# Block products of a fused attention and feed-forward kernel: stores and y loads issued by GpSimd, blocks and weights by SyncE in order of need, two mixing units at later tiles

**Profiler page.** How to read it: one execution, slowest core, us unless ns; L and a number is a source line. 1 busy time by engine, 2 the same in 40 slices (tenths; PEclk the granted TensorE clock), 3 DMA queues, 4 the chain that set the end, 5 groups by cost and what they waited for, 6 DMA issues and landing times.

```text
span 977.3 us, 12914 instructions
## 1 busy us (share of the span) xinstructions
PE 902.2 (92%) x4746; PEld 423.8 (43%) x4746; DVE 742.8 (76%) x1099; ACT 392.9 (40%) x403; POOL 143.9 (15%) x95
## 2 busy tenths in 40 slices
PE   0589999999999999999999997999999999579997
PEld 0234444444455456444444443444444444234443
DVE  7988665996899999789898895456796781378673
ACT  2556656998935444223323322022431330042140
POOL 0014322683235810000000000000000000000000
PEclk9999999999999999999999999999999999889999
DMA  7897988898989100254553436473422497542321
GB/s 296 307 323 279 323 284 289 307 325 281 301 280 350 60 1 1 98 194 151 194 192 142 183 140 205 171 287 113 162 89 95 164 343 261 179 137 102 107 86 65
DMA packets 76986, 192.19 MB, mean 197 GB/s; under 512 B 8192, under 2 KB 22528, under 8 KB 75904
## 3 DMA queue, kind: packets, MB, share of 16 engines
q1 hardware_dynamic: 76928, 191.41, 56.0%
HBM read 132.66 MB, written 58.72 MB: 196 GB/s over the span
## 4 chain that ended last, share of the span: by engine, by line
PE 56%; DVE 26%; DMA 8%; ACT 4%; issue 4%; SPq 1%; DVEq 0%; ACTq 0%
PE ps L1539 18%; PE ps L1782 8%; PE ps L1784 8%; PE ps L1783 8%; DVE RX L1371 4%; PE ps L1685 3%; PE ps L1686 3%; PE ps L1687 3%; DMA out_t<-RQ 3%; DMA RC<-in_ctx_t 2%; DVE RX L1374 2%; DVE XY L1010 2%; DVE RX L1359 2%; DVE wst L1203 2%; DVE RQ L1343 1%
## 5 line engine op out<-in xcount | busy, mean ns | idle before, releaser
L1685 PE MATMUL ps<-XY,R 128*128 128x512 f16 x512 | 195.6, 382 | 7.8 <-DVE R L1210 6.0
L1686 PE MATMUL ps<-XY,R 128*128 128x512 f16 x512 | 195.5, 382 | 0.0
L1687 PE MATMUL ps<-XY,R 128*128 128x512 f16 x512 | 195.3, 382 | 0.0
L1782 PE MATMUL ps<-XY,R 128*128 128x512 f16 x448 | 170.6, 381 | 16.9 <-DVE R L1447 16.6
L1783 PE MATMUL ps<-XY,R 128*128 128x512 f16 x448 | 170.6, 381 | 0.0
L1784 PE MATMUL ps<-XY,R 128*128 128x512 f16 x448 | 170.6, 381 | 0.0
L1539 PE MATMUL ps<-R,RQ 128*128 128x512 f16 x512 | 111.6, 379 | 4.4 <-DVE XY L988 4.4
L888 ACT ACTIVATE acc<-acc,rsel,bnst 128x512 f32<-128x512 f32 x32 | 26.0, 814 | 187.1 <-DVE acc L1486 187.1
L1685 PEld LDWEIGHTS ps<-XY,R 128*128 128x128 f16 x512 | 50.5, 99 | 67.7 <-DVE R L1210 6.9
L1539 PEld LDWEIGHTS ps<-R,RQ 128*128 128x128 f16 x512 | 49.7, 98 | 66.2 <-issue 4.0
L1687 PEld LDWEIGHTS ps<-XY,R 128*128 128x128 f16 x512 | 50.4, 98 | 61.3 <-issue 1.7
(11 more groups left out here) (188 smaller groups left out, 1304.6 us busy)
## 6 DMA issues: line engine op xcount, KB each, us to landing
RC<-in_ctx_t SPq DMA_DIRECT2D x64, 512.0 KB, 5.4
XY<-in_x SPq DMA_DIRECT2D x16, 1024.0 KB, 7.8
XY<-in_xT SPq DMA_DIRECT2D x32, 512.0 KB, 7.3
y_kept<-XY SPq DMA_DIRECT2D x32, 512.0 KB, 6.7
RQ<-y_kept SPq DMA_DIRECT2D x64, 256.0 KB, 2.6
out_t<-RQ SPq DMA_DIRECT2D x64, 256.0 KB, 3.6
mixed_rows<-RX SPq DMA_DIRECT2D x16, 1024.0 KB, 4.0
RX<-in_w_t SPq DMA_DIRECT2D x32, 512.0 KB, 5.5
```

Of the source, the lines that this page charges most:

```text
L1685: pe.matmul(acc, w_hi[s][:, k, :], hi, start=(k == 0), stop=False)
L1686: pe.matmul(acc, w_hi[s][:, k, :], lo, start=False, stop=False)
L1687: return pe.matmul(acc, w_lo[s][:, k, :], hi, start=False, stop=(k == NK - 1))
L1782: pe.matmul(acc, p_hi[i][:, k, :], hi, start=(k == 0), stop=False)
```

**Old kernel.**

| | before |
|---|---|
| median of 3 runs | 982.07 us |
| the profiled execution: its own time / its span | 979.1 us / 977.3 us |
| TensorE matmul busy (share of the span) | 902.2 us (92%) |
| VectorE / ScalarE / GpSimd busy | 742.8 / 392.9 / 143.9 us |
| mean granted TensorE clock | 0.981 |
| y load (`RQ<-y_kept`), 256 KB, median from issue to landing | 2.6 us |
| store (`out_t<-RQ`), 256 KB, median from issue to landing | 3.6 us |

**Computes.**

```python
def reference(x, ctx, s1, z1, s2, z2, weight, bias, centroids, assignments):
    # x: 2 x 1024 x 2048, ctx: 2 x 2048 x 2048, weight: 2048 x 2048, centroids: 64 x 2048
    x = x + matmul(fake_quant(layernorm(x), s1, z1), fake_quant(ctx, s2, z2))   # y
    xn = layernorm(x).reshape(-1, 2048)
    hits = softmax(xn @ centroids.T / 0.1) > 0.01
    query_sel, cluster_sel = any(hits, axis=1), any(hits, axis=0)
    row_sel = cluster_sel[assignments]
    dense = xn @ weight.T + bias
    return x + where(query_sel[:, None] & row_sel[None, :], dense, 0)
```

**Change tried.** In the block products (pieces 32 to 63) GpSimd issues each store and the y load of two pieces later, with semaphores of its own. SyncE issues only blocks and raw weights there: block 0 one step earlier, and in step 3 the order is block 1, 2, 3, raw 0, 1, 2, block 4, raw 3, block 5, 6. Of the mixing units, those that followed pieces 21 and 22 follow pieces 24 and 25, the first two of the last plain pair (feature tiles 6 and 7). The raw weights of the first step are loaded after the last unit is saved, which is now behind piece 25.

```diff
@@ -181,7 +181,9 @@
         PIECES += [(1 - w // (NW // 2), OP + 2 * (w % (NW // 2)) + i, c)
                    for w in range(NW) for i, c in ((0, 0), (1, 1), (1, 0), (0, 1))]
         NTILES = len(PIECES)
-        UNIT_AT = {n: u for u, n in enumerate([3] + [GA * o + g for o in range(1, OP - 2) for g in range(GA - 1)])}
+        N0 = GA * (OP - 2)
+        UNIT_AT = {n: u for u, n in enumerate([3] + [GA * o + g for o in range(1, OP - 3) for g in range(GA - 1)]
+                                              + [GA * (OP - 3), N0, N0 + 1])}
         assert len(UNIT_AT) == B * KH
 
         HALF = KH // 2
@@ -258,6 +260,7 @@
             "logit_ready soft_step shift_ready exp_ready hits_ready count_ready csel_ready rsel_ready "
             "diag_ready qb_ready qbc_ready member_step picked_ready").split()]
         waited = sem("waited")
+        stored_w, y_in_w = [[sem(f"{k}{n}") for n in range(2)] for k in ("stored_w", "y_in_w")]
         peak_ready, peaks_out, peak_step = [sem(n) for n in "peak_ready peaks_out peak_step".split()]
         xn_saved, t_saved, t_step, t_high, t_in = [sem(n) for n in "xn_saved t_saved t_step t_high t_in".split()]
         raw_in = [sem(f"raw_in{n}") for n in range(4)]
@@ -311,6 +314,30 @@
 
         def col(n):
             return cst[:, n:n + 1]
+
+        F0 = first_tile(0)
+
+        def stored_at(n):
+
+            return (stored[n % 2], 16 * (n // 2 + 1)) if n < F0 else (stored_w[n % 2], 16 * ((n - F0) // 2 + 1))
+
+        def y_in_at(n):
+            return (y_in[n % 2], 16 * (n // 2 + 1)) if n < F0 + 2 else (y_in_w[n % 2], 16 * ((n - F0) // 2))
+
+        def load_y(eng, n):
+
+            if n < NTILES:
+                b, o, c = PIECES[n]
+                if n >= 2:
+                    eng.wait_ge(*stored_at(n - 2))
+                eng.dma_start(out_sb[n % 2], y_d[b, o, :, c * G:(c + 1) * G]).then_inc(y_in_at(n)[0], 16)
+
+        def store_tile(eng, n):
+
+            b, o, c = PIECES[n]
+            wait(eng, final_step, n + 1)
+            at = b * MB + c * G
+            eng.dma_start(out_t[o, :, at:at + G], out_sb[n % 2]).then_inc(stored_at(n)[0], 16)
 
         block = ctx.enter_context(nc.Block())
 
@@ -418,19 +445,9 @@
                 wait(sp, wlo_ready, o - 1)
                 sp.dma_start(w_f[s], w_t[o]).then_inc(w_in[s], 16)
 
-            def load_y(n):
-
-                if n < NTILES:
-                    b, o, c = PIECES[n]
-                    wait(sp, stored[n % 2], 16 * (n // 2))
-                    sp.dma_start(out_sb[n % 2], y_d[b, o, :, c * G:(c + 1) * G]).then_inc(y_in[n % 2], 16)
-
             def store(n):
-                b, o, c = PIECES[n]
-                wait(sp, final_step, n + 1)
-                at = b * MB + c * G
-                sp.dma_start(out_t[o, :, at:at + G], out_sb[n % 2]).then_inc(stored[n % 2], 16)
-                load_y(n + 2)
+                store_tile(sp, n)
+                load_y(sp, n + 2)
 
             def store_unit(u):
 
@@ -464,12 +481,8 @@
                     return b_rows[:, a, r, :, l, c, :]
                 return t_rows[:, HALF * a:HALF * (a + 1), r, l, c, :]
 
-            def load_block(w, i):
-
-                if w != NW // 2 - 1 or i >= NP:
-                    return
-                if i > 0:
-                    wait(sp, product_ready, products_of(w, i - 1))
+            def load_block(i):
+
                 for a in range(2):
                     for l in range(2):
                         sp.dma_start(part_of_block(b_area, t_area, SECOND_AT[i], a, l),
@@ -483,7 +496,7 @@
             for s in range(2):
                 wait(sp, kept[s], 16 * NT)
             for n in range(2):
-                load_y(n)
+                load_y(sp, n)
             for o in range(OP - 2):
                 for n in range(GA * o, GA * o + GA):
                     store(n)
@@ -491,40 +504,38 @@
                         load_w(o + 4, o % 2)
                     if n in UNIT_AT:
                         store_unit(UNIT_AT[n])
-            for blk in range(4):
-                load_raw(0, blk)
-            n0 = GA * (OP - 2)
-            for n in range(n0, n0 + 4):
+            for n in range(N0, N0 + 4):
                 store(n)
+                if n in UNIT_AT:
+                    store_unit(UNIT_AT[n])
+                if n == max(UNIT_AT):
+                    for blk in range(4):
+                        load_raw(0, blk)
             wait(sp, xn_saved, 16 * 4)
-            wait(sp, dense_ready, n0 + 4)
+            wait(sp, dense_ready, N0 + 4)
             for q in range(4):
                 sp.dma_start(XYh[:, 4 * q:4 * q + 4, 0:2 * MB], t_d[1, 4 * q:4 * q + 4].rearrange("n p m -> p n m")).then_inc(t_in, 16)
-            store(n0 + 4)
-            store(n0 + 5)
+            store(N0 + 4)
+            store(N0 + 5)
             load_raw(1, 0)
             load_raw(1, 1)
-            store(n0 + 6)
+            store(N0 + 6)
             load_raw(1, 2)
             load_raw(1, 3)
-            store(n0 + 7)
+            store(N0 + 7)
             for w in range(NW):
-                m = first_tile(w)
-                for i in range(4):
-                    load_block(w, i)
-                store(m)
-                load_block(w, 4)
-                load_raw(w + 2, 0)
-                load_raw(w + 2, 1)
-                load_block(w, 5)
-                store(m + 1)
-                load_block(w, 6)
-                load_raw(w + 2, 2)
-                store(m + 2)
-                load_raw(w + 2, 3)
-                store(m + 3)
-            for s in range(2):
-                wait(sp, stored[s], 16 * NTILES // 2)
+                if w == NW // 2 - 2:
+                    load_block(0)
+                for step in (1, 2, 3, "raw 0", "raw 1", "raw 2", 4, "raw 3", 5, 6):
+                    if not isinstance(step, int):
+                        load_raw(w + 2, int(step[-1]))
+                    elif w == NW // 2 - 1:
+                        wait(sp, product_ready, products_of(w, step - 1))
+                        load_block(step)
+            for n in range(F0 - 2, F0):
+                sp.wait_ge(*stored_at(n))
+            for n in range(NTILES - 2, NTILES):
+                sp.wait_ge(*stored_at(n))
 
 
         @block.gpsimd
@@ -608,10 +619,15 @@
             last.then_inc(member_step, 1)
             for o in range(2, OP):
                 over_partitions(o, o % 2)
-            for w in range(NW):
-                pool.wait_ge(pmax_ready, w + 1)
-                pool.partition_all_reduce(pair_w[w % 2][:, 1:2], pair_w[w % 2][:, 0:1], P,
-                                          bass.bass_isa.ReduceOp.max).then_inc(pall_ready, 1)
+            for w in range(NW + 1):
+                if w < NW:
+                    pool.wait_ge(pmax_ready, w + 1)
+                    pool.partition_all_reduce(pair_w[w % 2][:, 1:2], pair_w[w % 2][:, 0:1], P,
+                                              bass.bass_isa.ReduceOp.max).then_inc(pall_ready, 1)
+                if w > 0:
+                    for n in range(first_tile(w - 1), first_tile(w)):
+                        store_tile(pool, n)
+                        load_y(pool, n + 2)
 
 
         @block.scalar
@@ -869,7 +885,7 @@
             for half in range(2):
                 for o in range(OP - 2, OP):
                     for g in range(GB * half, GB * half + GB):
-                        mask_tile(o, g)
+                        mask_and_unit(o, g)
                         if (o, g) == (OP - 2, GA - 1):
                             for i in (0, 1, 2):
                                 part_high(0, i)
@@ -1338,7 +1354,7 @@
                 if o == 0:
                     dve.wait_ge(qbc_ready, n + 1)
                 dve.tensor_tensor(t, t, q_bc[:, at:at + G], ALU.mult).then_inc(select_step, 1)
-                dve.wait_ge(y_in[n % 2], 16 * (n // 2 + 1))
+                dve.wait_ge(*y_in_at(n))
                 dve.wait_ge(select_step, n + 1)
                 dve.tensor_tensor(u, u, t, ALU.add).then_inc(final_step, 1)
 
@@ -1459,20 +1475,19 @@
 
             for o in (OP - 2, OP - 1):
                 out_scale(o, o % 2)
-            n0 = GA * (OP - 2)
-            for n in range(n0, n0 + 4):
-                finish(n)
+            for n in range(N0, N0 + 4):
+                finish_and_mix(*TILES[n])
             pair_max(0)
-            finish(n0 + 4)
+            finish(N0 + 4)
             pair_scale(0)
             mix_weights(0)
-            finish(n0 + 5)
+            finish(N0 + 5)
             for i in (0, 1, 2):
                 part_low(0, i)
-            finish(n0 + 6)
+            finish(N0 + 6)
             for i in (3, 4):
                 part_low(0, i)
-            finish(n0 + 7)
+            finish(N0 + 7)
             for i in (5, 6):
                 part_low(0, i)
             pair_out_scale(0)
@@ -1767,7 +1780,7 @@
                 pe.wait_ge(plo_ready, products_of(w, i))
                 before = NP * w + i - 8
                 if before < 0:
```

(2 more changed lines are left out.)

**After the run.** Change in run time: -2.4%.

The changed kernel takes 957.65 us (median of 4 runs, 955.4 to 958.37) against 982.46 us before (median of 4 runs): ratio 0.9762, 95% interval 0.9739 to 0.9786, which is 21 to 26 us less.

The account below looks back on a forecast made before the run. TensorE was taken to set the end in the kernel's second half; 16.6 + 1.8 + 5.3 + 2.0 - 1 = 24.7 us off 982.07 gave 957.5 us, 8 times in 10 between 951 and 967.

Parts of the forecast that it names:

- The small hole: Wait of 5.3 us ahead of a dense tile, for the last plain weight tile's low half; forecast to go.
- The clock: TensorE's slow clock behind its two waits: 1.8 us back in the block products, at most 2.0 us behind the dense tile.
- the large hole: TensorE's wait of 16.6 us ahead of a block product, for raw weights late in SyncE's queue; forecast to go.
- GpSimd's cost in the steps: GpSimd issuing stores and y loads in the block products: a microsecond more for each, hidden by about 9.5 us between finishes.
- the feared slower kernel of 989 us: GpSimd needs some 5 us per transfer, VectorE falls behind 4 us in each of eight pairs; slower given 0.04.
- only the last store adds one or two at the end: End of the kernel: GpSimd's last store lengthens it by one or two us, entered as 1 us of loss.
- The rest of the sum, 25.7 us: The forecast gains without the loss at the end: 16.6 + 1.8 + 5.3 + 2.0 us.
- 18.4 were forecast: Gain forecast in the block products: the wait of 16.6 us and 1.8 us of slow clock behind it.
- The last raw block: Raw block 3 in the block products: issue around 810 to 820 us, its pair ready before 844 us.

**Why the prediction was right, and which term it mis-sized.**

**The main cause.** The kernel lost its time in one queue. SyncE's queue held raw weights behind fetches, stores, and y loads that wait for a store to land; from a store to the y load behind it it took 7.5 to 8.7 us there beside 14 MB of block fetches. TensorE stood 16.6 us for weights whose last raw block was issued at 840.83 us. In the changed kernel it is issued at 801.69 us, and TensorE waits for nothing from 540 us to its last matmul. With the queues and the order changed and the mixing units left alone, the kernel took 965.82 us against 981.51 us before, 15.7 us less, and its block products took 289.9 us from first to last matmul, as in the changed kernel, against 309.0 us before.

**Order or second issuer.** The prediction took the two together. In the block products each does most of the work and neither all of it: with one queue and the old order, and the mixing units moved as in the changed kernel, TensorE waited 19.7 us there. With the new order on SyncE alone, TensorE still waited 6.3 us, for blocks, and the kernel took 962.22 us. With GpSimd issuing the stores and the old order kept, it waited 5.0 us, for weights, and the kernel took 962.79 us. Both together leave no wait, with about 9.5 us in hand. From the first to the last matmul of the block products these two kernels took 298.1 and 296.6 us, the changed one 289.9.

**The small hole.** Predicted: a wait of 5.3 us ahead of a plain tile, and up to 2.0 us of slow clock behind it, go when two mixing units leave VectorE's queue ahead of the last plain weight split. Right: the wait is gone, and with the queues already changed the move was worth 7 to 8 us (965.82 against 957.65 us; 6.8 us by the ratios to the kernel before). Not foreseen: it is worth that only once the other hole is gone. Moved alone, the kernel took 977.76 us, 3.8 us less, because the block products then waited 19.7 us instead of 16.9.

**The clock.** Predicted: 1.8 us come back behind the large hole and 2.0 us at most behind the small one. The granted clock of the kernel before was 0.66 in the 5 us behind the large hole and 0.83 in the 10 us behind the small one, that is 1.7 us each; in the changed kernel it is 1.00 there. TensorE had stood idle before each of the slow stretches. In the 17 us of the large hole the clock was 0.60, near its lower level (0.50, 1.2 GHz), and from 866 us on it was 1.00 again.

**GpSimd's cost in the steps.** Predicted: about a microsecond per transfer, hidden. Right in the outcome: TensorE waited for nothing there. A quiet store and the y load behind it are 2.92 us apart on GpSimd (715.92 and 718.84 us) against 2.29 us on SyncE (684.80 and 687.09 us before), 0.6 us more. The landings counted with, 3.6 us for the store and 2.6 us for y, were medians of the whole span; beside the fetches the changed kernel's were 3.1 to 8.5 us (median 7.1) and 3.7 to 7.7 us (median 6.6). Even so, after GpSimd has taken over, VectorE waits only 0.9 us for a y. The Trainium skill, "DMA: Bandwidth & Descriptors", section "Specifications", gives about 1 us to the first byte for transfers issued by GpSimd and about 0.6 us for those of SyncE, 0.4 us apart. The trace agrees in sign and size: of its 0.6 us, 0.2 are the longer issue record (0.56 against 0.34 us) and 0.4 the longer wait behind it. So the feared slower kernel of 989 us did not come.

**The term that failed.** Predicted: "only the last store adds one or two at the end", 1 us in the sum. It adds 3.8 us: from VectorE's last sum to the end of the span 6.6 us, against 2.8 us before. With the last step's transfers given back to SyncE the end is 2.8 us again and the kernel takes 953.48 us, 4.2 us less. The rest of the sum, 25.7 us, was taken from the rows and shows as a last matmul that starts 24.5 us earlier. The sum with the right end is about 22 us, or some 960 us, and the measured interval of 21 to 26 us less holds it. The medians gave 24.8 us, so the missed 2.8 us at the end were made good by as much gain that no term forecast. Part of it is in the traces: the block products became 19.1 us shorter, where 18.4 were forecast. The rest is within the spread of single runs, 3 us, and stays open. That the median of 957.65 us fell so close to 957.5 is therefore luck.

**A time that was off without effect.** The last raw block was expected between 810 and 820 us and went out at 801.69. The block products began 5.4 us earlier, and block 0 no longer stood in the step of the fetches. With the mixing units left at their old places they began at 664.47 us instead of 656.63, and the last raw block went out at 809.54.

**What to carry to other kernels.**

Put no transfer that feeds the bottleneck engine behind one that waits for another transfer to land: in one in-order queue every landing time, here 7.5 to 8.7 us under load, is paid by all that follow. Give the waiting pairs an issuer of their own and order the rest by when each is needed; either alone left 5.0 or 6.3 us of waiting here. Look at what else the new issuer does: its own work now stands behind those waits, and here VectorE once waited 2.3 us for it, off the path that counted. Two holes in one chain need not add up when removed one at a time, and the last transfers of a kernel are best issued where the end is short.

**What the runs showed of the hardware.**

- The last store issued by GpSimd started at 950.32 us and landed 2.6 us after its issue, as the trace has it, yet the span went on until 956.6 us with no engine busy and, from 953 us on, no bytes moving. Stores of GpSimd in the steps ahead do not cause this: with the last step's on SyncE the end was 2.8 us, and its last store, issued at 946.65 us, landed after 2.3 us, 0.4 us before the end of the span. What happens in these 3.7 us the profile does not show, and it stays open.
- The record of a GpSimd transfer is 0.55 us long, its landing 2.6 to 8.5 us away. The Trainium skill, "Perfetto Trace Analysis", section "DMA Instruction — SWDGE (GPSIMD)", says that such a record ends when the descriptors are made and not when the data has moved; the trace agrees, 0.55 us against 2.6 us for the last store.
- A 256 KB store landed in 2.3 us (SyncE) or 2.6 us (GpSimd) in a quiet stretch. Beside the block fetches (DMA share 0.8 to 0.9) the four stores issued in that step took 5.0 to 8.7 us, median 7.6, issued by SyncE in the kernel before, and 3.1 to 8.5 us, median 7.1, issued by GpSimd in the changed one.
